# Reordering the second attention: z of later pairs made ahead, values copied by two engines, GpSimd's splits held back at layer norms, the router's choice moved up

## The chip, the cores and the metric

The kernel runs on the 8 cores of one Trainium2 chip, each on 16 of the 128 sequences, without communication between cores. The metric is the device time in microseconds of the slowest core. TensorE (PE) multiplies, VectorE (DVE) and ScalarE (ACT) work on tiles in SBUF and PSUM, GpSimd (POOL) on tiles in SBUF and as issuer of some DMAs, SyncE (SP) issues the other DMAs.

## The reference

Two layers over x of 128 sequences x 64 tokens x 128 features, each a gated cross attention to a context of the same shape, then a gated mixture of experts:

```python
x = x + tanh(g_xattn[0]) * attention0(layernorm(x), ctx)           # 16 heads of 8
x = x + tanh(g_ffn[0])   * moe0(layernorm(x))                      # 32 experts, best 8
x = x + tanh(g_xattn[1]) * attention1(layernorm(x), ctx, mask)     # 16 heads of 64
x = x + tanh(g_ffn[1])   * moe1(layernorm(x))                      # 8 experts, best 2
# attention1: q = z @ Wq.T; k, v = split(ctx @ Wkv.T); softmax(q k.T / 8, masked) v, @ Wout.T + b_out
# moe1: logits = z @ router.T; weights = softmax of the 2 largest;
#       sum over these 2 of weight * (gelu(z @ w1.T + b1) @ w2.T + b2)
```

All is float32. Products that need it are made of three float32r products of a high and a low part of each operand (high x high, high x low, low x high).

## The kernel before

A core has 8 token tiles of 128 tokens (two sequences each). Four stages follow each other: first attention, first experts, second attention (`attention_1`), second experts (`experts_1`). Each stage is a block with one hand-written program per engine; semaphores order the engines, and each engine works through its own list strictly in order.

The second attention goes over four pairs of tiles, i = 0 to 3 (256 tokens each). For a pair TensorE makes the scores of the two halves t = 0, 1 (`score`, lines 1321 and 1331), the output product of the pair before (`output`, L1362 to 1364), queries and keys of the next pair in four chunks each (`make_q`, `make_keys`), the turned probabilities (`turn_probs`, L1341), the product with the values (`weigh_values`, L1353) and the next pair's values in four chunks (`make_values`, L1309 to 1311). Query, key and value chunks go through three PSUM banks in a fixed order; a chunk waits until the chunk three places before it was copied out. In the last pair two of the four values chunks (`V_LATE = 2`) are left for that pair itself.

VectorE takes the maximum and subtracts it (`softmax_shift`, L1155 and L1157), sums the exponentials (`denominators`, L1162 and L1164), copies all values chunks out of PSUM (`keep_values`, L1141), makes the low part of the attention output (`output_low`, L1169), adds the projected output to x (`update`, L1146) and does the layer norms. ScalarE does the exponentials, copies queries, keys and turned probabilities, and makes the high part of the output (`output_high`, L1245). GpSimd multiplies the exponentials by the reciprocal denominators (`normalize`, L1110, four operations a pair) and, between pairs, splits the second experts' weights into high and low parts (`split(k)`, eight chunks: a conversion L1124, a drain, a subtraction L1126), each after a load that it issues itself (L1115); `load(k + 2)` follows `split(k)`. The splits stand after the normalizations: chunks 0 and 1 after pair 0, 2 to 4 after pair 1, 5 to 7 after pair 2.

Queries need z, the normalized x, turned so that features lie on partitions, in a high and a low part: `fa.normalize` (VectorE, L114), `fa.turn_z` (TensorE, L343, into a part of the bank `late`), `fa.high_part` (ScalarE, L350), `fa.low_part` (VectorE, L354). Pairs 0 and 1 have theirs from the stage before. z of pair i + 1 was made at the head of pair i, for i = 1 and 2, between the two halves of scores. The layer norm of tiles 4 to 7 (statistics, `variance`, `scale`: 18 small operations, lines 61 to 104, each group followed by a drain) stands on VectorE after the denominators of pair 0; that of tiles 0 to 3, which feed the second experts, in pair 2.

In pair 3 the router of the second experts is served for the first four tiles (group 0): `f1.normalize` (L114, four operations), `f1.turn_z` (L145), high and low part, `f1.logits` (L162), then on VectorE a copy of the logits (L277), a comparison of all pairs of experts (L182, L183), the counting (`count_before`, L189, L192) and `choose_two`, which gives ScalarE the argument of a tanh. The second group follows in `experts_1`, woven into its loop over 32 chunks q: `f1.low_part` at q = 13, after the `combine` of that step (L1585, L1589), logits at q = 16.

Of the kernel before, what the change touches and what calls it, by code (L numbers as in the profile page):

```python
# [260 lines left out]
class Front1(Front):  # L261
# [13 lines left out]
    def compare_logits(self, dve, n, bank):  # L275
        dve.wait_ge(self.logits_mm, n + 1)
        dve.tensor_copy(self.logit[:, :, :], bank[:, 0:4 * E1].rearrange("p (t e) -> p t e", t=4)).then_inc(self.read_logits, 1)  # L277
        dve.drain()
        self.compare(dve, self.logit[:, :, :])
# [762 lines left out]
V_LATE = 2  # L1042
# [10 lines left out]
def attention_1(nc, s, a):  # L1053
# [6 lines left out]
    with ExitStack() as ctx:  # L1060
# [22 lines left out]
        k_mm, k_ready, v_mm, v_ready = sem("k_mm"), sem("k_ready"), sem("v_mm"), sem("v_ready")  # L1083
# [19 lines left out]
        def _(pool):  # L1103
# [26 lines left out]
            for i in range(N):  # L1130
                normalize(i)
                for k in ((0, 1), (2, 3, 4), (5, 6, 7), ())[i]:
                    split(k)
                    if k + 2 < 8:
                        load(k + 2)

        @block.vector
        def _(dve):
            def keep_values(i, c):
                dve.wait_ge(v_mm, 4 * i + c + 1)  # L1140
                dve.tensor_copy(values[:, c // 2, (c % 2) * 512:(c % 2) * 512 + 512], bank_of(("v", i, c))).then_inc(v_ready, 1)  # L1141
# [37 lines left out]
            for i in range(N):  # L1179
                last = i == N - 1  # L1180
                if 0 < i < N - 1:
                    fa.normalize(dve, i + 1)
                if last:
                    f1.normalize(dve, 0)
                softmax_shift(i, 0)
                if 0 < i < N - 1:
                    fa.low_part(dve, i + 1, turned)
# [5 lines left out]
                if i == 0:  # L1193
                    s.ln.statistics(dve, 4, 4)
                    s.ln.variance(dve, 4, 4)
                    s.ln.scale(dve, 4, 4)
                if last:
                    for c in range(V_LATE, 4):
                        keep_values(i, c)
                    f1.compare_logits(dve, 0, for_experts)  # L1200
                if i > 0:
                    update(i - 1)
                if i == N - 2:
                    s.ln.variance(dve, 0, 4)
                    s.ln.scale(dve, 0, 4)
                if last:
                    f1.count_before(dve)
                    f1.choose_two(dve)
# [5 lines left out]
                else:  # L1214
                    keep_values(i + 1, 0)
                    output_low(i, 0, 0)
                    keep_values(i + 1, 1)
# [6 lines left out]
                    output_low(i, 1, 1)  # L1224

        @block.scalar
        def _(act):
            def keep_keys(i, c):
                act.wait_ge(k_mm, 4 * i + c + 1)
                act.activation(keys[:, 2 * c:2 * c + 2, :], bank_of(("k", i, c)), ACT.Copy, bias=0.0).then_inc(k_ready, 1)  # L1230

# [49 lines left out]

        @block.tensor
        def _(pe):
            def bank_free(chunk):

                at = ORDER.index(chunk)
                if at > 2:
                    kind, i, c = ORDER[at - 3]
                    pe.wait_ge({"q": fa.q_ready, "k": k_ready, "v": v_ready}[kind], 4 * i + c + 1)
# [54 lines left out]
            def weigh_values(i, t):  # L1344
                pe.wait_ge(v_ready, 4 * i + 2 * t + 2)
# [40 lines left out]
            pe.wait_ge(fa.zT_ready, 2)  # L1386
            for i in range(N):
# [4 lines left out]
                if 0 < i < N - 1:  # L1392
                    if i > 1:
                        pe.wait_ge(x_new, i - 1)
                    else:
                        pe.wait_ge(experts_added, 1)
                    fa.turn_z(pe, i + 1, turned)
                if last:
                    pe.wait_ge(v_ready, 4 * i + V_LATE)
                    f1.turn_z(pe, 0, for_experts)  # L1400
                score(i, 1)
                if 0 < i < N - 1:
                    pe.wait_ge(fa.zT_ready, i + 2)
                if i > 0:
                    output(i - 1)
                if last:
                    for c in range(V_LATE, 4):
                        make_values(i, c)
                    turn_y(i - 1)
                    f1.logits(pe, 0, for_experts)  # L1410
                else:
                    for c in range(4):
# [341 lines left out]
```

## Time and profile before

| what | value |
|---|---|
| median of 3 runs | 387.12 us (386.07 to 387.59) |
| the profiled execution, in all | 388.21 us |
| its span on the slowest core (core 3) | 386.3 us |
| spans of the 8 cores | 378.8 to 386.3 us |
| TensorE busy | 327.3 us, 85% of the span |
| VectorE busy | 285.5 us, 74% |
| ScalarE busy | 214.5 us, 56% |
| GpSimd busy | 141.7 us, 37% |
| the second attention on core 3 | 178 to 284 us |

The span reaches from the first to the last instruction of a core; the execution's time holds a little more around it. Busy time counts instructions at work, not waits. The granted clock is the share of TensorE's full 2.4 GHz that it was given; 0.5 is its other level, 1.2 GHz.

### The profile page before, as it was taken

What the parts mean: (1) busy time and instruction counts of PE and PEld (TensorE: products, weight loads), DVE (VectorE), ACT (ScalarE), POOL (GpSimd) and SP (SyncE); (2) the same over time, 40 slices, a digit from 0 to 9 for tenths busy, and PEclk for the clock granted to TensorE, in tenths of its full rate; (3) what the DMA queues carried; (4) which work ended last, traced back from release to release, by engine and by line L of the source; (5) the groups of instructions that cost most, each with busy time, mean ns of one, the idle gap of its engine ahead of it and who ended that gap; (6) DMA issues with size and microseconds to landing.
All of it is one profiled execution on the core that took longest, in us unless ns stands there. A gap on an engine that the chain in (4) does not pass through costs nothing. (4 is left out here: it accounts for less than half of the span.)

```text
span 386.3 us, 7104 instructions; the slowest of 8 cores (378.8 to 386.3 us)
## 1 busy us (share of the span) xinstructions
PE 327.3 (85%) x2682; PEld 262.5 (68%) x2682; DVE 285.5 (74%) x569; ACT 214.5 (56%) x364; POOL 141.7 (37%) x107
## 2 busy tenths in 40 slices
PE   0658987649999999999996998949599899999994
PEld 0447765437786777687774977837488677888883
DVE  2587768887958758744898758898728869777776
ACT  1676775624574543554570653713647667877770
POOL 3477874541544654542093466852200000000000
PEclk9978989588999999999996998968879989999998
DMA  4830412000000000001103012200007000420000
GB/s 121 221 136 7 127 61 68 2 1 3 0 0 3 0 1 2 0 1 61 50 7 105 2 58 67 78 24 0 2 3 218 2 0 1 162 59 28 2 0 27
DMA packets 7569, 16.50 MB, mean 43 GB/s; under 512 B 2016, under 2 KB 2656, under 8 KB 7536
## 3 DMA queue, kind: packets, MB, share of 16 engines
q1 hardware_dynamic: 5952, 11.80, 10.3%
q0 software_dynamic: 1152, 4.19, 3.4%
q8 instruction: 21, 0.34, 0.4%
q10 hardware_dynamic: 432, 0.07, 0.1%
q14 instruction: 12, 0.10, 0.1%
HBM read 15.50 MB, written 0.56 MB: 42 GB/s over the span
## 5 line engine op out<-in xcount | busy, mean ns | idle before, releaser
L915 POOL TENSOR_TENSOR e_hidden_lo<-e_hidden,e_hidden_hi 128x512 fp32r<-128x512 f32 x32 | 41.6, 1301 | 52.7 <-ACT e_hidden_hi L928 52.4
L1548 ACT ACTIVATE e_active<-e_up,b_sb 128x512 f32<-128x512 f32 x64 | 44.1, 693 | 21.3 <-PE e_up L1513 19.3
L1579 DVE TENSOR_TENSOR e_hidden_lo<-e_active,e_hidden_hi 128x512 fp32r<-128x512 f32 x64 | 43.7, 691 | 16.3 <-ACT e_hidden_hi L1539 14.7
L993 DVE TENSOR_TENSOR e_raised<-e_up,e_gated 128x512 f32<-128x512 f32 (+1 forms) x34 | 23.4, 689 | 22.0 <-PE e_up L843 16.6
L938 ACT ACTIVATE e_gated<-e_gate 128x512 f32<-128x512 f32 (+1 forms) x34 | 20.2, 595 | 24.6 <-PE e_gate L843 24.5
L928 ACT ACTIVATE e_hidden_hi<-e_hidden 128x512 fp32r<-128x512 f32 x34 | 21.3, 629 | 19.4 <-DVE e_hidden L975 19.2
L1539 ACT ACTIVATE e_hidden_hi<-e_active 128x512 fp32r<-128x512 f32 x48 | 30.1, 626 | 0.0
L1110 POOL TENSOR_TENSOR a_probs<-a_probs,a_rden 128x512 f32<-128x512 f32 x16 | 16.4, 1048 | 32.0 <-DVE a_rden L1164 32.0
L1511 PE MATMUL e_up<-zT_hi,w_hi 128*128 128x512 f32 x64 | 25.9, 405 | 0.3 <-PEq L1060 0.3
L1512 PE MATMUL e_up<-zT_lo,w_hi 128*128 128x512 f32 x64 | 25.8, 403 | 0.0
L1513 PE MATMUL e_up<-zT_hi,w_lo 128*128 128x512 f32 x64 | 25.7, 402 | 0.0
L717 PE MATMUL a_scores<-a_kz,a_qm 128*128 128x256 f32 x64 | 20.5, 477 | 3.2 <-ACT a_qm L612 3.2
L1261 ACT ACTIVATE a_probs<-a_probs 128x1024 f32<-128x1024 f32 x8 | 8.5, 1061 | 24.0 <-DVE a_probs L1157 24.0
L975 DVE TENSOR_TENSOR e_hidden<-e_spread,e_raised 128x512 f32<-128x512 f32 x32 | 21.8, 680 | 0.0
L463 POOL TENSOR_TENSOR a_probs<-a_probs,a_rden 128x1024 f32<-128x1024 f32 x8 | 15.2, 1902 | 17.2 <-DVE a_rden L534 17.2
L1141 DVE COPY a_values<-a_work 128x512 f32<-128x512 f32 x16 | 10.7, 681 | 11.4 <-PE a_work L1311 11.3
L717 PEld LDWEIGHTS a_scores<-a_kz,a_qm 128*128 128x128 f32 x64 | 14.6, 239 | 6.4 <-ACT a_qm L612 3.9
L841 PE MATMUL e_gate<-zT_hi,w_hi 128*128 128x512 f32 (+1 forms) x34 | 14.4, 422 | 4.6 <-PEq L376 4.6
L1126 POOL TENSOR_TENSOR w_lo<-a_staging,w_hi 128x1024 fp32r<-128x1024 f32 x6 | 14.2, 2371 | 8.4 <-issue 8.4
L468 POOL TENSOR_TENSOR w_lo<-a_staging,w_hi 128x1280 fp32r<-128x1280 f32 x5 | 14.6, 2935 | 0.0
L1331 PEld LDWEIGHTS a_scores<-a_keys,fa_q 64*64 64x64 f32 x512 | 11.6, 182 | 4.3 <-issue 4.3
L1511 PEld LDWEIGHTS e_up<-zT_hi,w_hi 128*128 128x128 f32 x64 | 12.1, 190 | 3.6 <-issue 0.6
(259 smaller groups left out, 993.3 us busy)
## 6 DMA issues: line engine op xcount, KB each, us to landing
a_staging<-in_w_moe POOLq DMA_DIRECT2D x8, 512.0 KB, 3.9
e_spread<-f_rows SPq DMA_DIRECT2D x16, 256.0 KB, 6.5
a_staging<-in_w_moe SPq DMA_DIRECT2D x5, 640.0 KB, 6.6
fa_q<-in_w_attn SPq DMA_DIRECT2D x4, 512.0 KB, 7.3
out<-x_sb SPq DMA_DIRECT2D x2, 256.0 KB, 2.0
x_sb<-in_x SPq DMA_DIRECT2D x1, 384.0 KB, 8.2
ctxT_sb<-in_ctxT SPq DMA_DIRECT2D x1, 384.0 KB, 8.2
a_v_in<-in_v_in SPq DMA_DIRECT2D x1, 320.0 KB, 8.8
```

The lines of the kernel that those rows point to most:

```text
L717: last = pe.matmul(scores[:, t, half, :, b, :], q, kz[:, 2 * t + b, :, :], start=True, stop=True)
L915: pool.tensor_tensor(hidden_lo[:, g % RING, :], hidden[:, g % RING, :], hidden_hi[:, g % RING, :].bitcast(F32), ALU.subtract).then_inc(hid ...
L928: act.activation(hidden_hi[:, g % RING, :], hidden[:, g % RING, :], ACT.Copy, bias=0.0).then_inc(hidden_hi_ready, 1)
L938: act.activation(gated[0:m, g % 2, :], gate[0:m, g % 2, :], ACT.Silu, bias=0.0).then_inc(gated_ready, 1)
L975: dve.tensor_tensor(hidden[:, g % RING, :], spread[:, j % 2, :], raised[:, g % 2, :], ALU.mult).then_inc(hidden_ready, 1)
L993: dve.tensor_tensor(raised[0:m, g % 2, :], up[0:m, g % 2, :], gated[0:m, g % 2, :], ALU.mult).then_inc(raised_ready, 1)
L1511: pe.matmul(up[:, q % 4, :], w_hi, z_hi, start=True, stop=False)
L1512: pe.matmul(up[:, q % 4, :], w_hi, z_lo, start=False, stop=False)
L1513: pe.matmul(up[:, q % 4, :], w_lo, z_hi, start=False, stop=True).then_inc(up_mm, 1)
L1539: act.activation(hidden_hi[:, g % RING, :], active[:, g % 4, :], ACT.Copy, bias=0.0).then_inc(hi_ready, 1)
L1548: act.activation(active[:, q % 4, :], up[:, q % 4, :], ACT.Gelu, bias=s.b1[:, q:q + 1]).then_inc(active_ready, 1)
L1579: dve.tensor_tensor(lo, active[:, g % 4, :], hi.bitcast(F32), ALU.subtract).then_inc(lo_ready, 1)
```

## The change

- z of pair 2 is made in pair 0, right after its layer norm: normalized on VectorE before the output's low parts, turned on TensorE after the second product with values, its high and low parts at the end of the pair. z of pair 3 is made in pair 1, after `update(0)`; TensorE turns it after the keys of pair 2. The halves of scores in pairs 1 and 2 then have no turn between them.
- Values chunks 0 and 1 of pairs 1 to 3 and chunks 2 and 3 of pair 3 are copied by ScalarE; VectorE keeps chunks 2 and 3 of pairs 1 and 2. The semaphore is split in two.
- GpSimd does split 0 before the first normalization, splits 1 and 2 after pair 0, 3 to 5 after pair 1, 6 and 7 after pair 2. Split 1 waits until VectorE has ended the layer norm behind pair 0, split 6 until it has ended the one behind pair 2 (`chained`).
- The router's z is normalized at the end of pair 2; its logits are made ahead of the two late values chunks; comparing, counting and choosing stand ahead of `update(2)`.
- In `experts_1` the low part of the second group's z moves from behind a `combine` to before it.

```diff
+                if k == 1:
+                    pool.wait_ge(chained, 1)
                 if k == 6:
+                    pool.wait_ge(chained, 2)
                     pool.wait_ge(fa.q_mm, 4 * N)
...
-            for i in range(N):
-                normalize(i)
-                for k in ((0, 1), (2, 3, 4), (5, 6, 7), ())[i]:
+            for i in range(-1, N):
+                if i >= 0:
+                    normalize(i)
+                for k in ((0,), (1, 2), (3, 4, 5), (6, 7), ())[i + 1]:
...
@@ vector, for i in range(N)
-                if 0 < i < N - 1:
-                    fa.normalize(dve, i + 1)
-                if last:
-                    f1.normalize(dve, 0)
                 softmax_shift(i, 0)
-                if 0 < i < N - 1:
-                    fa.low_part(dve, i + 1, turned)
                 softmax_shift(i, 1)
...
                     s.ln.scale(dve, 4, 4)
+                    dve.drain().then_inc(chained, 1)
                 if last:
-                    for c in range(V_LATE, 4):
-                        keep_values(i, c)
-                    f1.compare_logits(dve, 0, for_experts)
+                    f1.copy_logits(dve, 0, for_experts)
+                    f1.compare_logits(dve)
+                    f1.count_before(dve)
+                    f1.choose_two(dve)
                 if i > 0:
                     update(i - 1)
                 if i == N - 2:
                     s.ln.variance(dve, 0, 4)
                     s.ln.scale(dve, 0, 4)
+                    dve.drain().then_inc(chained, 1)
+                if i == 1:
+                    fa.normalize(dve, 3)
+                if i == 1:
+                    fa.low_part(dve, 3, turned)
                 if last:
-                    f1.count_before(dve)
-                    f1.choose_two(dve)
...
                 else:
-                    keep_values(i + 1, 0)
+                    if i == 0:
+                        fa.normalize(dve, 2)
                     output_low(i, 0, 0)
-                    keep_values(i + 1, 1)
...
                     output_low(i, 1, 1)
+                    if i == 0:
+                        fa.low_part(dve, 2, turned)
+                    if i == N - 2:
+                        f1.normalize(dve, 0)
@@ scalar
-                if 0 < i < N - 1:
-                    fa.high_part(act, i + 1, turned)
...
+                if i == 1:
+                    fa.high_part(act, 3, turned)
+                if last:
+                    for c in range(V_LATE, 4):
+                        keep_values(i, c)
                 for t in range(2):
                     keep_turned(i, t)
                 output_high(i, 0)
                 if last:
                     f1.tanh(act, 0)
+                if not last:
+                    keep_values(i + 1, 0)
+                    keep_values(i + 1, 1)
                 output_high(i, 1)
+                if i == 0:
+                    fa.high_part(act, 2, turned)
@@ tensor
                 score(i, 0)
-                if 0 < i < N - 1:
-                    if i > 1:
-                        pe.wait_ge(x_new, i - 1)
-                    else:
-                        pe.wait_ge(experts_added, 1)
-                    fa.turn_z(pe, i + 1, turned)
...
                 if last:
+                    f1.logits(pe, 0, for_experts)
                     for c in range(V_LATE, 4):
                         make_values(i, c)
                     turn_y(i - 1)
-                    f1.logits(pe, 0, for_experts)
...
+                if i == 1:
+                    pe.wait_ge(x_new, 1)
+                    fa.turn_z(pe, 3, turned)
                 turn_probs(i, 0)
...
                 weigh_values(i, 1)
+                if i == 0:
+                    pe.wait_ge(experts_added, 1)
+                    fa.turn_z(pe, 2, turned)
@@ experts_1, vector
                     low(g)
+                    if g == 13:
+                        f1.low_part(dve, 1, turned[:, :])
                     if g % 4 == 1 and g > 8:
                         combine(g // 4 - 2)
...
-                        if q == 13:
-                            f1.low_part(dve, 1, turned[:, :])
```

## Rows read from the trace of the kernel before

**Rows 1.** Busy time by stage, last stretch of the second attention; columns above it.
```profile
core 3: us, PE busy (x) PEld busy (x) DVE busy (x) ACT busy (x) POOL busy (x), PEclk, DMA share, GB/s
...
257.00:284.00 27.00, 20.80 (x332) 18.27 (x326) 19.07 (x33) 9.74 (x16) 5.85 (x5) 0.75 0.01 1
```

**Rows 2.** TensorE's waits, 178 to 285 us: us in total, times, longest.
```profile
PE a_scores L1321 <- DVE a_o_lo L1169: 4.6, 2, 4.0
PE a_work L1309 <- DVE a_values L1141: 2.8, 1, 2.8
...
PE late L343 <- DVE fa_z L114: 1.8, 1, 1.8
```

**Rows 3.** VectorE in order of time: start us, us, engine, line, operation.
```profile
75.37 3.07 DVE L182 TENSOR_TENSOR larger<-f_groups 128x256 f32<-128x256 f32 x1
...
198.86 2.23 DVE L92 TENSOR_SCALAR ln_rstd<-ln_var 128x4 int32<-128x4 int32 x1
...
204.30 0.16 DVE L102 TENSOR_TENSOR ln_step<-ln_step,ln_var 128x4 f32<-128x4 f32 x1
204.54 0.16 DVE L104 SCALAR_TENSOR_TENSOR ln_rstd<-ln_step,ln_rstd 128x4 f32<-128x4 f32 x1
...
252.42 0.16 DVE L104 SCALAR_TENSOR_TENSOR ln_rstd<-ln_step,ln_rstd 128x4 f32<-128x4 f32 x1
...
254.46 1.88 DVE L1169 TENSOR_TENSOR a_o_lo<-a_scores,a_o_hi 128x512 fp32r<-128x512 f32 x3
256.25 3.22 DVE L114 TENSOR_SCALAR z<-x_sb,ln_mean,ln_rstd 128x128 f32<-128x128 f32 x4
...
267.94 0.25 DVE L1164 RECIPROCAL a_rden<-a_den 128x16 f32<-128x16 f32 x1
```

**Rows 4.** GpSimd in order of time; brackets: idle before, and its releaser.
```profile
75.27 5.92 POOL L468 TENSOR_TENSOR w_lo<-a_staging,w_hi 128x1280 fp32r<-128x1280 f32 x2
...
198.69 2.38 POOL L1126 TENSOR_TENSOR w_lo<-a_staging,w_hi 128x1024 fp32r<-128x1024 f32 x1 [0.32 <-issue]
...
201.96 1.05 POOL L1124 CAST w_hi<-a_staging 128x1024 fp32r<-128x1024 f32 x1
...
240.60 4.05 POOL L1110 TENSOR_TENSOR a_probs<-a_probs,a_rden 128x512 f32<-128x512 f32 x4 [0.51 <-DVE a_rden L1164]
```

**Rows 5.** GpSimd's waits, 178 to 285 us: total, times, longest.
```profile
POOL a_probs L1110 <- DVE a_rden L1164: 32.0, 4, 12.6
POOL w_lo L1126 <- issue: 8.4, 6, 3.0
```

**Rows 6.** The page's groups of instructions: busy, mean ns of one, idle before.
```profile
L1155 DVE TENSOR_REDUCE a_top<-a_scores 128x16 f32<-128x1024 f32 x8 | 9.8, 1221 | 3.5 <-PE a_scores L1331 3.5
```

**Rows 7.** TensorE in order of time, second attention.
```profile
187.35 1.16 PE L1331 MATMUL a_scores<-a_keys,fa_q 64*64 64x64 f32 x64
...
193.42 0.38 PE L1298 MATMUL a_work<-cT_hi,attn_hi 128*128 128x256 f32 x1 [0.76 <-ACT fa_q L368]
...
213.56 0.39 PE L1362 MATMUL late<-a_o_hi,attn_hi 128*128 128x256 f32 x1
...
236.32 0.51 PE L1362 MATMUL late<-a_o_hi,attn_hi 128*128 128x256 f32 x1
...
247.41 1.16 PE L1353 MATMUL a_scores<-a_pT,a_values 64*64 64x64 f32 x64 [0.30 <-ACT a_pT L1237]
...
255.29 1.19 PE L1321 MATMUL a_scores<-mask_add,pick 128*128 128x512 f32 x2 [4.03 <-DVE a_o_lo L1169]
...
261.50 1.99 PE L1331 MATMUL a_scores<-a_keys,fa_q 64*64 64x64 f32 x64
```

**Rows 8.** VectorE and TensorE in the second experts, in order of time.
```profile
304.90 0.75 DVE L1585 SCALAR_TENSOR_TENSOR e_part<-e_out_e,b_sb,e_spread 128x512 f32<-128x512 f32 x1
...
306.35 0.69 DVE L155 TENSOR_TENSOR zT_lo<-late,zT_hi 128x512 fp32r<-128x512 f32 x1
...
307.09 1.06 PE L162 MATMUL late<-f_router,zT 128*128 128x8 f32 x8 [1.60 <-DVE zT_lo L155]
...
308.33 0.63 PE L1512 MATMUL e_up<-zT_lo,w_hi 128*128 128x512 f32 x1
```

More of the change, by code:

```diff
@@ L273, in __init__, with copy_logits @@
         self.weights_stored = ctx.enter_context(nc.semaphore("f1_weights_stored"))
-    def compare_logits(self, dve, n, bank):
+    def copy_logits(self, dve, n, bank):
         dve.wait_ge(self.logits_mm, n + 1)
@@ L278, in compare_logits @@
         dve.drain()
+    def compare_logits(self, dve):
         self.compare(dve, self.logit[:, :, :])
@@ L1081, in attention_1 @@
         out_sum, turned = late[:, 0:2 * P], late[:, 2 * P:4 * P]
-        k_mm, k_ready, v_mm, v_ready = sem("k_mm"), sem("k_ready"), sem("v_mm"), sem("v_ready")
+        k_mm, k_ready, v_mm = sem("k_mm"), sem("k_ready"), sem("v_mm")
+        v_ready = [sem("v_ready_even"), sem("v_ready_odd")]
+        chained = sem("chained")
         scores_mm, shifted, exped, den_ready, normed = (sem("scores_mm"), sem("shifted"), sem("exped"),
@@ L1140, in keep_values @@
                 dve.wait_ge(v_mm, 4 * i + c + 1)
-                dve.tensor_copy(values[:, c // 2, (c % 2) * 512:(c % 2) * 512 + 512], bank_of(("v", i, c))).then_inc(v_ready, 1)
+                dve.tensor_copy(values[:, c // 2, (c % 2) * 512:(c % 2) * 512 + 512],
+                                bank_of(("v", i, c))).then_inc(v_ready[c // 2], 1)
             def update(k):
@@ L1230, in keep_keys, with keep_values @@
                 act.activation(keys[:, 2 * c:2 * c + 2, :], bank_of(("k", i, c)), ACT.Copy, bias=0.0).then_inc(k_ready, 1)
+            def keep_values(i, c):
+                act.wait_ge(v_mm, 4 * i + c + 1)
+                act.activation(values[:, c // 2, (c % 2) * 512:(c % 2) * 512 + 512], bank_of(("v", i, c)), ACT.Copy,
+                               bias=0.0).then_inc(v_ready[c // 2], 1)
             def keep_turned(i, t):
@@ L1288, in bank_free @@
                     kind, i, c = ORDER[at - 3]
-                    pe.wait_ge({"q": fa.q_ready, "k": k_ready, "v": v_ready}[kind], 4 * i + c + 1)
+                    if kind == "v":
+                        pe.wait_ge(v_ready[c // 2], 2 * i + c % 2 + 1)
+                    else:
+                        pe.wait_ge(fa.q_ready if kind == "q" else k_ready, 4 * i + c + 1)
             def make_keys(i, c):
@@ L1344, in weigh_values @@
             def weigh_values(i, t):
-                pe.wait_ge(v_ready, 4 * i + 2 * t + 2)
+                pe.wait_ge(v_ready[t], 2 * i + 2)
                 pe.wait_ge(pT_ready, 4 * i + 2 * t + 2)
@@ L1385, in _ @@
                     turn_experts()
-            pe.wait_ge(fa.zT_ready, 2)
             for i in range(N):
@@ L1409, in _ @@
                     turn_y(i - 1)
-                    f1.logits(pe, 0, for_experts)
                 else:
+                    pe.wait_ge(fa.zT_ready, i + 2)
                     for c in range(4):
@@ L1417, in _ @@
                         make_keys(i + 1, c)
+                if i == 1:
+                    pe.wait_ge(x_new, 1)
+                    fa.turn_z(pe, 3, turned)
                 turn_probs(i, 0)
@@ L1611, in _ @@
                             f1.normalize(dve, 1)
-                        if q == 13:
-                            f1.low_part(dve, 1, turned[:, :])
                         if q == 16:
-                            f1.compare_logits(dve, 1, turned[:, :])
+                            f1.copy_logits(dve, 1, turned[:, :])
+                            f1.compare_logits(dve)
                         if q == 17:
```

5 lines of the change are left out of this document (2 added, 3 removed).

## Prediction

> **What bounds the kernel now.** The time is that of the slowest core, and that core's trace is the one I read. The profiled execution took 388.21 us in all, 1.9 us more than its span; the median of the runs is 387.12, so the sum below is made against 388.21 and the result then moved down by 1.1 us. I read four views in this order. First the table of busy time by stage. The second attention runs from 178 to 284.4 us, and in its last stretch TensorE is busy 20.8 of 27 us at a granted clock of 0.75, while VectorE, ScalarE and GpSimd are not full either [rows 1]. So this stage is bound by waits, and the waits also pull TensorE from its 2.4 GHz level to 1.2 GHz. After it the last expert stage runs TensorE nearly without gaps to its end, so a microsecond won before it reaches the end whole.
>
> Second, TensorE's waits in the stage: the longest end on VectorE [rows 2]. There are 4.6 us for the low parts of the attention output, 2.8 for a values copy, 1.8 for a normalized z. Third, VectorE's own sequence shows why it is late: the layer norm's tiny operations take 0.16 us alone and up to 2.23 us at other times [rows 3]. Fourth, GpSimd beside it: the 2.23 us operation, started at 198.86, ends at 201.09, and the GpSimd operation that ran meanwhile ends at 201.07 [rows 4]. The clearest case is in the first attention: a comparison started at 75.37 took 3.07 us and ended at 78.44; GpSimd's two operations of 2.96 us each change over at 78.23 [rows 3, 4]. A VectorE operation with its operands in SBUF waits until the running GpSimd operation is over. The subtractions that read PSUM don't show it (0.63 us each beside GpSimd [rows 3]).
>
> The page SBUF — State Buffer of the Trainium skill (its section on the shared port pair) says this as a rule: VectorE with two SBUF inputs or in a two-port mode, and GpSimd, lock a shared pair for whole instructions, and the loser blocks fully. The trace agrees, with 3.07 us for the comparison.
>
> **The change, step by step** (times on the old trace's scale). *Layer norm behind pair 0.* Old end 204.70 [rows 3]. GpSimd's normalization still covers its first three operations, to 197.4; after that GpSimd now waits for the chain. The 15 operations left follow each other at 0.24 us (204.30 to 204.54 [rows 3]), so the chain ends at 197.4 + 3.6 = 201.0: 3.7 us earlier. Behind it stand z of pair 2 (two operations, one of them behind GpSimd's 1.05 us conversion [rows 4]: 202.4), four output subtractions and two values copies at 0.63, to 206.1. TensorE then has only the second half of scores, about 1.7 us at the high clock (a group of 1.16 us [rows 7] and two mask matmuls of some 0.3). The output product starts at 207.85, before at 213.56 [rows 7]: **5.7 us**. Some 2.8 of these are the clock: at the low level a half of scores takes 1.99 + 1.2 us instead of 1.7 [rows 7], and both were run so. The values copies that move to ScalarE, eight of 16 at some 0.6 us, hide in its idle time: it is busy 9.7 of 27 us in the last stretch [rows 1]. Without that cover they would cost 1.2 us a pair.
>
> TensorE waits about 0.6 us for z(2). I keep the high clock there, because a wait of 0.76 us was followed by matmuls at the high level, 0.38 us and less [rows 7].
>
> *Pair 1.* VectorE is free at 206.45, after the low part of z(2). A pass over a half's 1,024 columns takes 1.22 us [rows 6]; two passes for each of two halves and 1.45 for the first denominator release GpSimd at 212.8. TensorE: output product to 210.8, three of four query chunks to 212.9, a wait of 0.6 us for the fourth (ScalarE frees its bank after its second exponential), then a turn, and keys to 217.2. z(3) is normalized between GpSimd's pieces and is there by then; its turn adds 0.3 to TensorE, and its high part 0.4 to ScalarE, which keeps pace. From the turned probabilities (217.6) the rest of the pair runs without a wait, 7.2 us, and in pair 2 the old turn of z with its waits is gone: both halves of scores run at the high level and the output product starts at 228.3, before at 236.3 [rows 7]: **8.0 us** by here.
>
> *GpSimd in pair 1 becomes the tight engine.* Between two normalizations it has three splits with their loads. A split right after a load waits inside, ahead of its subtraction: 8.4 us in six such waits, the longest 3.0 [rows 5]; three follow no load and are short like the 0.32 [rows 4], so the others average 2.5. Such a split costs 1.05 + 2.5 + 2.36 and 0.9 for the next load's issue, 6.8 us; the first needs 4.5. The normalization ends at 217.1, so the next one starts at 217.1 + 4.5 + 2 x 6.8 = 235.2, while its denominators are ready at 232.9: 2.3 us late. Before, they just met (0.51 us of idle ahead of 240.60 [rows 4]). Query and key products hide most of it, to 237.3; GpSimd's four pieces end at 239.3, the turns at 240.05, and the first product with values starts at 240.15, before at 247.41 [rows 7]: **7.25 us**, 0.75 given back.
>
> *Layer norm behind pair 2.* It starts at 235.6 and now runs into the late normalization, to 239.3; about six of its 18 operations get through at the changes between GpSimd's pieces, the rest need 12 x 0.24. It ends near 242.5, before at 252.58 [rows 3].
>
> *The router's z.* The second release of GpSimd starts splits 6 and 7 at once: 1.05 + 0.2 + 2.36, twice, 7.2 us in a row. The four operations for z come behind four output subtractions, at 245.7. As with the comparison at 75.37, one VectorE operation gets in at each change of GpSimd's operations; so the fourth ends when GpSimd is through, at 250.5. By the other bound, that all four pass at the first change, z is there at 247.4. The nearest row is the old z, 3.22 us for four, held by one operation to its end [rows 3]; there GpSimd had nothing more queued, here it has two. I take 250.5, against 259.47 before: **9.0 us**. TensorE idles from 245.6, so its clock falls as before and the second half of scores is as slow as before [rows 7].
>
> *Last pair.* From its scores on (263.5 before [rows 7]) to the last low part VectorE leads. It loses two values copies (1.2 us), but compares and chooses during GpSimd's normalization, which follows the denominators of 268.2 [rows 3] for 4.1 us: three blocked operations where there were two, about 0.9 more. Net **0.3**; bounds 0 and 1.2. The router's logits move ahead of two values chunks and wait 0.3 us for the low part; the turns that follow wait for GpSimd anyway, so nothing. The first split, moved ahead of all pairs, costs nothing: GpSimd idled up to 12.6 us before a normalization, the first [rows 5]. Without that cover it would cost 4.5.
>
> *Experts.* TensorE idles 1.60 us before the second group's logits, then runs 8 matmuls at the low level, 0.43 apart instead of 0.23 [rows 8]. The low part moves ahead of a combine that took 304.90 to 306.35, 1.45 us [rows 8]; the bank that this combine frees is wanted some 2 us after it comes free. Gain 1.45 + 1.55 = **3.0**; if VectorE, which falls behind there, takes the clock's part back, 1.5.
>
> Sum: 9.0 + 0.3 + 3.0 = 12.3 us; 388.2 - 12.3 = 375.9 for this execution, 374.8 for the median.
>
> By the skill's lock rule (SBUF — State Buffer, the shared port pair) the change puts the router's z where it must lose: by that rule z comes at 250.5, without it at 247.4, and the sums would be 12.3 and 15.4 us.
>
> **Rivals.** *Bigger* (chance 0.20): z passes between the splits. For it: GpSimd drains for some 0.2 us between conversion and subtraction, room for more than one operation. z at 247.4 gives 3.1 us more: 371.7. *The clock falls at the new short waits* (0.18): z(2), the fourth query chunk, GpSimd's pieced release in pair 2. A fall costs 1.4 us for each half of scores, some 3 us as between pairs 0 and 1. Against it: the 0.76 us wait. One or two falls, 4.5 us: 379.3. *The freed time comes to nothing* (0.04): the end would have to follow another engine, and only VectorE in the experts comes near; it would have to hold 12 us: 387. *Slower* (0.04): the held-back splits are paid for by the normalizations. GpSimd is one queue; a split that waits for the chain stands in front of the next normalization. If each wait after a load were some 8 us rather than 2.5 (three of these splits lie ahead of a normalization), 16.5 us would come on a path that has 12.3 to give: 391. It decides from 6.6 us each; the trace's widest is 3.0.
>
> **How the numbers follow.** The forecast holds 0.54, with its own range 372.5 to 377.6 (z between its bounds by a third, experts 1.5 to 3, last pair 0 to 1.2, a short fall of the clock). The range for 8 in 10 reaches into both neighbours: 370.5 to 380.5. About 0.5%, 1.9 us, can be told from no change; all cases but the last two are beyond it: faster 0.92, same 0.04, slower 0.04.
>
> **What would show it.** Right: no layer-norm operation over 1.1 us behind pair 0; output products starting 5 to 6 us earlier in pair 1 and 8 in pair 2; GpSimd's third normalization starting 2 to 3 us after its denominators; the router's z stretched over splits 6 and 7; TensorE's longest wait in front of that z; no wait over 0.4 us before the second logits. It would be wrong if the first chain ended later than 202, if the score matmuls of pairs 1 and 2 showed the 1.99 us groups, or if TensorE stalled on a bank that ScalarE's copies free late.

## The result, and the profile after

| | before | changed |
|---|---|---|
| median, us | 387.25 (386.07 to 387.59, 4 runs) | 374.49 (373.91 to 374.76, 4 runs) |
| ratio, 95% interval | | 0.968 [0.9661, 0.9699] |
| profiled execution, us | 388.21 | 374.76 |
| second attention, key product to first `e_up`: slowest core; median of 8 cores | 105.8; 103.6 | 96.9; 94.4 |
| second experts, first to last `e_up`: same core; median | 90.2; 89.6 | 87.1; 87.15 |

12.8 us came off, where 12.3 were forecast. In four of the experiments below one execution ran at a lower granted clock on the cores of one die; the medians hold it, the ratios don't. In the profiled executions the 13.45 us are 8.9 in the second attention, 3.1 in the second experts and 1.4 ahead of both: the second attention began that much earlier on the core that was slowest after (core 1) than on the one that was slowest before (core 3). To set a time of core 1 beside one of [rows 1 to 8], add 1.4.

The page of the changed kernel, its span and busy times:

```profile
span 373.0 us, 7109 instructions; the slowest of 8 cores (369.3 to 373.0 us)
...
PE 319.7 (86%) x2682; PEld 257.1 (69%) x2682; DVE 278.7 (75%) x561; ACT 218.3 (59%) x372; POOL 142.1 (38%) x107
```

Its last stretch of the attention, by the table of stages (columns as in [rows 1]); below it TensorE's waits, 176 to 285 us, as in [rows 2]:

```profile
245.00:272.00 27.00, 18.29 (x330) 15.98 (x330) 21.52 (x33) 10.91 (x18) 9.33 (x7) 0.82 0.00 1
```

```profile
PE a_work L145 <- DVE z L114: 4.1, 1, 4.1
PE a_scores L1369 <- POOL a_probs L1114: 2.3, 6, 0.5
PE late L1390 <- DVE a_o_lo L1178: 2.1, 1, 2.1
PE late L345 <- DVE fa_z L114: 1.6, 2, 1.1
PE a_scores L1349 <- DVE a_o_lo L1178: 1.2, 3, 0.6
PE a_scores L1381 <- issue: 1.2, 1, 1.2
```

The stage is still bound by waits: TensorE is busy 18.29 of 27 us at a clock of 0.82. But the waits of [rows 2] are gone or short, 4.0 for a low part and 2.8 for a values copy among them. One long wait is left, for the router's z.

VectorE in order of time, with the rows that answer to [rows 3]:

```profile
194.04 0.95 DVE L67 TENSOR_TENSOR ln_mean<-ln_stats 128x4 f32<-128x4 f32 x1
...
199.11 0.16 DVE L104 SCALAR_TENSOR_TENSOR ln_rstd<-ln_step,ln_rstd 128x4 f32<-128x4 f32 x1
199.44 1.34 DVE L114 TENSOR_SCALAR fa_z<-x_sb,ln_mean,ln_rstd 128x128 f32<-128x128 f32 x2 [0.17 <-issue]
...
213.96 2.79 DVE L114 TENSOR_SCALAR fa_z<-x_sb,ln_mean,ln_rstd 128x128 f32<-128x128 f32 x2
...
235.57 3.76 DVE L67 TENSOR_TENSOR ln_mean<-ln_stats 128x4 f32<-128x4 f32 x1
...
242.62 0.16 DVE L104 SCALAR_TENSOR_TENSOR ln_rstd<-ln_step,ln_rstd 128x4 f32<-128x4 f32 x1
...
245.69 4.46 DVE L114 TENSOR_SCALAR z<-x_sb,ln_mean,ln_rstd 128x128 f32<-128x128 f32 x4
```

GpSimd beside it, as in [rows 4]:

```profile
199.41 1.04 POOL L1131 CAST w_hi<-a_staging 128x1024 fp32r<-128x1024 f32 x1 [3.44 <-DVEq L1200]
...
211.37 4.05 POOL L1114 TENSOR_TENSOR a_probs<-a_probs,a_rden 128x512 f32<-128x512 f32 x4
...
225.52 2.36 POOL L1133 TENSOR_TENSOR w_lo<-a_staging,w_hi 128x1024 fp32r<-128x1024 f32 x1 [4.60 <-issue]
...
235.26 4.04 POOL L1114 TENSOR_TENSOR a_probs<-a_probs,a_rden 128x512 f32<-128x512 f32 x4
242.92 1.04 POOL L1131 CAST attn_hi<-a_staging 128x1024 fp32r<-128x1024 f32 x1 [3.62 <-DVEq L1211]
...
247.69 2.38 POOL L1133 TENSOR_TENSOR attn_lo<-a_staging,attn_hi 128x1024 fp32r<-128x1024 f32 x1 [0.15 <-issue]
```

Read the two together. GpSimd idles until the first layer norm is over (199.27) and until the second is over (242.78). Behind pair 0 no operation of the chain takes over 1.01 us. Behind pair 2 the first operation that GpSimd can block, started at 235.57, ends at 239.33, with the fourth piece of the normalization (239.30). The router's z, started at 245.69, ends at 250.15, just behind the last subtraction of the splits (250.07).

TensorE in order of time, as in [rows 7, 8]:

```profile
206.36 0.38 PE L1390 MATMUL late<-a_o_hi,attn_hi 128*128 128x256 f32 x1
...
216.89 0.41 PE L345 MATMUL late<-ident_sb,fa_z 128*128 128x128 f32 x2 [1.14 <-DVE fa_z L114]
217.13 1.91 PE L1369 MATMUL a_scores<-ident_sb,a_probs 128*128 128x128 f32 x16
...
228.14 0.39 PE L1390 MATMUL late<-a_o_hi,attn_hi 128*128 128x256 f32 x1
...
239.94 1.16 PE L1381 MATMUL a_scores<-a_pT,a_values 64*64 64x64 f32 x64
...
250.30 1.08 PE L145 MATMUL a_work<-ident_sb,z 128*128 128x128 f32 x4 [4.13 <-DVE z L114]
...
252.17 1.99 PE L1359 MATMUL a_scores<-a_keys,fa_q 64*64 64x64 f32 x64
...
267.25 0.27 PE L1381 MATMUL a_scores<-a_pT,a_values 64*64 64x64 f32 x2 [1.17 <-issue]
269.63 0.55 PE L1390 MATMUL late<-a_o_hi,attn_hi 128*128 128x256 f32 x1 [2.10 <-DVE a_o_lo L1178]
...
272.54 0.36 PE L1391 MATMUL late<-a_o_lo,attn_hi 128*128 128x256 f32 x1
272.74 0.28 PE L1392 MATMUL late<-a_o_hi,attn_lo 128*128 128x256 f32 x1
...
295.25 1.06 PE L162 MATMUL late<-f_router,zT 128*128 128x8 f32 x8
```

The output products start at 206.36 and 228.14 (213.56 and 236.32 in [rows 7]), no group of scores in pairs 1 and 2 takes more than 1.16 us, on any of the eight cores, and the second group's logits start after 0.09 us, which was 1.60 in [rows 8].

Core 1 was an unlucky one. On the other seven cores z(3) was through in 1.46 to 1.48 us instead of 2.79, and GpSimd's longest wait after a load between pairs 1 and 2 was 2.3 to 2.8 instead of 4.60. Their attention took 93.7 to 94.8 us, core 1's 96.9.

### The profile page after: what moved, and what is told of

Same layout as the page of the kernel before. It is cut to its first block and busy times, and to the rows that moved or that the text cites. A ratio compares the mean times of both kernels' runs of the same rounds, so it can differ in the third digit from the quotient of the medians.

```text
span 373.0 us, 7109 instructions; the slowest of 8 cores (369.3 to 373.0 us)
## 1 busy us (share of the span) xinstructions
PE 319.7 (86%) x2682; PEld 257.1 (69%) x2682; DVE 278.7 (75%) x561; ACT 218.3 (59%) x372; POOL 142.1 (38%) x107
## 5 line engine op out<-in xcount | busy, mean ns | idle before, releaser
L870 PE MATMUL e_spread<-weightsT,pick 128*128 128x512 f32 x32 | 13.3, 417 | 1.4 <-DVE e_hidden L977 1.4
L860 PE MATMUL late<-e_hidden_hi,w_hi 128*128 128x512 f32 (+1 forms) x34 | 13.9, 410 | 0.2 <-DVE e_hidden_lo L1036 0.2
```

## The experiments

Twelve kernels ran, in three sets of four, in the order of the table; the kernels of a set share their runs of the kernel before. "Against the changed kernel" is the difference of the two ratios (0.968 for the changed kernel) times 387 us. The interval of such a difference is some 1.1 us to either side in the second set and 1.6 to 2.0 in the first and the third, and smaller differences are not told apart from nothing. The last column is the median core's second attention in the profiled execution (103.6 us before, 94.4 in the changed kernel).

One thing differs between the sets that no edit explains. From 8 to 20 us behind the start of the second experts TensorE of the first two sets had a granted clock of 0.82 to 0.87 on cores 0 to 3 and of 0.91 to 1.00 on cores 4 to 7, though it was at work without a gap; before, in the changed kernel and in the third set it was 1.00 on all cores. Where the experts' code is that of the changed kernel, their stage took 87.7 to 87.85 us on the median core in those two sets, against 87.15.

| kernel | median, us | ratio [95% interval] | against the changed kernel, us | median core's attention, us |
|---|---|---|---|---|
| low part in the experts back | 376.03 | 0.9726 [0.9688, 0.9763] | +1.8 | 94.9 |
| splits not held | 383.40 | 0.9909 [0.9873, 0.9944] | +8.9 | 102.6 |
| all values copied by VectorE | 376.19 | 0.9728 [0.9687, 0.977] | +1.9 | 96.1 |
| router's z ahead of the second release | 370.46 | 0.9577 [0.9534, 0.9621] | -4.0 | 89.9 |
| loads on SyncE | 373.65 | 0.9657 [0.9637, 0.9678] | -0.9 | 91.6 |
| these two, first release behind z(2) | 370.26 | 0.9588 [0.9569, 0.9607] | -3.6 | 88.5 |
| z of pairs 2, 3 at its old place | 376.96 | 0.9755 [0.9734, 0.9776] | +2.9 | 95.6 |
| kernel before, splits held only | 378.56 | 0.9801 [0.9779, 0.9823] | +4.7 | 96.3 |
| choice at its old place | 373.27 | 0.9673 [0.9632, 0.9713] | -0.3 | 93.6 |
| first hold only | 377.13 | 0.9774 [0.9732, 0.9816] | +3.6 | 97.1 |
| second hold only | 380.23 | 0.9863 [0.9813, 0.9912] | +7.1 | 101.0 |
| both releases behind z, loads on GpSimd | 371.04 | 0.9618 [0.957, 0.9666] | -2.4 | 90.9 |

**The holds.** Taken away together, one at a time, and put alone into the kernel before (its `split`, with the two drains on VectorE and the new order of splits).

```diff
-                if k == 1:
-                    pool.wait_ge(chained, 1)
                 if k == 6:
-                    pool.wait_ge(chained, 2)
```

> The changed kernel, but GpSimd's splits 1 and 6 don't wait for the layer norms. Theory: split 1 runs into the chain behind pair 0, which ends some 4 us later; TensorE waits for the output's low parts and its clock falls (2.8 us); GpSimd is then on time in pair 2 (0.75 us back), and splits 6 and 7 run beside the chain instead of beside the router's z (some 1.6 us back): plus 4.5 us, 379. Rival, that GpSimd's backlog is what costs: without the holding the kernel is as fast or faster, 372 to 374.5.

> The changed kernel with the second hold taken away: GpSimd's splits of the attention weights wait for the layer norm behind pair 0 alone. Theory (with neither hold the kernel was slower by 9.1; of that some 5.5 were TensorE's longer wait for z(2), which this kernel keeps off, and the rest, 3 to 4, the stretched chain behind pair 2 less the router's z that is then not blocked): slower than the changed kernel by 3 to 4, about 378 (ratio about 0.977). Rival (what the second hold takes off the chain behind pair 2 it gives back at the router's z, which took 4.46 us in the changed kernel): within 0.7 of the changed kernel.

> The changed kernel with the first hold taken away: the splits run through the layer norm behind pair 0, and wait for the one behind pair 2. Theory (the chain behind pair 0 ends some 4 us later, TensorE waits some 5.5 us longer for z(2) and its clock falls with it): slower than the changed kernel by 5 to 6, about 380 (ratio about 0.982). Rival (the splits done early leave GpSimd free at pair 1's normalization, so that half is given back): slower by 3 or less.

> The kernel before with one edit alone: GpSimd's splits of the attention weights in the new order and held back at the layer norms; z, the values' copies, the router's choice and the low part of the experts' input as before. Theory (the chains behind pairs 0 and 2 and the router's z are freed of GpSimd, and that is worth about half the gain by itself): faster by about 6, 381 (ratio about 0.984). Rival (holding back and z ahead need each other, since without z ahead TensorE's clock falls behind pair 0 all the same): within 2 of the kernel before, 385 or more.

Without either hold 8.9 us of the 12.4 are lost, twice what was expected. VectorE's rows without the holds, the longest behind pairs 0 and 2, and TensorE's two longest waits:

```profile
197.25 2.40 DVE L75 SCALAR_TENSOR_TENSOR ln_var<-ln_rstd,ln_var 128x4 f32<-128x4 f32 x1
200.24 1.35 DVE L100 SCALAR_TENSOR_TENSOR ln_step<-ln_rstd 128x4 f32<-128x4 f32 x1
203.66 2.64 DVE L114 TENSOR_SCALAR fa_z<-x_sb,ln_mean,ln_rstd 128x128 f32<-128x128 f32 x2 [0.17 <-issue]
...
240.93 3.99 DVE L67 TENSOR_TENSOR ln_mean<-ln_stats 128x4 f32<-128x4 f32 x1
245.15 2.38 DVE L71 TENSOR_SCALAR ln_mean<-ln_mean 128x4 f32<-128x4 f32 x1
247.51 1.00 DVE L73 TENSOR_SCALAR ln_var<-ln_var 128x4 f32<-128x4 f32 x1
248.86 2.15 DVE L92 TENSOR_SCALAR ln_rstd<-ln_var 128x4 int32<-128x4 int32 x1
```

```profile
PE a_scores L1346 <- DVE a_o_lo L1175: 6.9, 2, 6.6
PE late L345 <- DVE fa_z L114: 5.9, 1, 5.9
```

The 2.38, 1.00 and 2.15 us are GpSimd's subtraction, conversion and subtraction, seen from VectorE. Each hold takes away one of the two waits: with the first alone TensorE waits 6.6 us for the low part behind pair 2 and 0.5 for z(2); with the second alone, 5.9 for z(2). Leaving off the second costs 3.6 us and leaving off the first 7.1, near the 3 to 4 and 5 to 6 expected. The rival for the second hold, that its gain is given back at the router's z, falls: without it z takes 1.11 us instead of 4.46, and the kernel is 3.6 slower all the same. Alone in the kernel before, the holds, with the new order of splits that no run parts from them, give 7.7 us (ratio 0.9801) where 6 were expected, so they don't need z ahead. All the rest without them gives 3.5 (ratio 0.9909). On the median core the attention's 9.2 us are 7.3 for the holds by themselves, and for the rest 1.0 without the holds and 1.9 with them; whether z ahead by itself needs the holds is not shown.

**z at its old place** between the halves of scores, with the holds.

```diff
+                if 0 < i < N - 1:
+                    fa.normalize(dve, i + 1)
...
-                if i == 1:
-                    fa.normalize(dve, 3)
```

> The changed kernel with the z of pairs 2 and 3 back between the halves of the scores of the pair ahead, GpSimd still held back. Theory (z ahead takes away TensorE's wait of 1.8 us before z(3) and keeps its clock up, worth about 3, less the waits of 0.5 and 1.1 us that it brings): slower than the changed kernel by 3 to 5, about 378 (ratio about 0.977). Rival (the holding back alone does it, and where z stands is worth nothing): within 0.7 of the changed kernel.

2.9 us slower, at the lower edge. On all eight cores TensorE waits 1.89 to 1.99 us between the halves in pair 1; on three of them, the slowest among these, the group of scores behind that wait takes 1.94 to 1.99 us instead of 1.16. The median core's attention is only 1.2 longer. So z ahead is worth between 1 and 3, by the wait and, on some cores, the clock.

**Values copied by VectorE alone**, again.

```diff
+                    keep_values(i + 1, 0)
                     output_low(i, 0, 0)
+                    keep_values(i + 1, 1)
```

> The changed kernel, but VectorE copies all values chunks, at their old places. Theory: two copies of 0.6 us more stand ahead of the output's low parts in pairs 0 and 1 (1.2 us each, on the path there), nothing in pair 2, where z waits for GpSimd anyway, and 1.2 us in the last pair: plus 2 to 3.5 us, 377. Rival, that the copies are hidden wherever they stand: below plus 0.7.

1.9 us slower, on the theory's edge, and 1.7 in the median core's attention: TensorE waits 3.0 us in all for low parts in front of scores, 1.2 in the changed kernel.

**The router's choice** back behind `update(2)`.

```diff
+                if i > 0:
+                    update(i - 1)
                 if last:
                     f1.count_before(dve)
                     f1.choose_two(dve)
-                if i > 0:
-                    update(i - 1)
```

> The changed kernel with the router's count and choice back behind the update of pair 2. Theory (the tail of the last pair hangs on ScalarE's high part and on TensorE, and not on VectorE, so the moved choice is off the path): within 0.7 of the changed kernel, 374.5. Rival (VectorE leads the last pair, as the prediction had it): slower by 0.5 to 1.2.

No difference. The counting operation (L189), 1.11 us beside the normalization when it was moved up, takes 0.41 at its old place, and on core 0 the time from the start of that normalization to the last low part is 10.24 us against 10.30. At the old place VectorE waits 0.34 to 0.75 us for ScalarE's high part on seven cores; in the changed kernel it goes from the logits' copy to the last low part without a wait over 0.15 us on seven. So the theory's half about ScalarE holds for this run and not for the changed kernel: the two engines end the pair almost together, and the moved choice earns nothing.

**The low part in the experts** behind the `combine` again.

```diff
-                    if g == 13:
-                        f1.low_part(dve, 1, turned[:, :])
                     if g % 4 == 1 and g > 8:
                         combine(g // 4 - 2)
...
+                        if q == 13:
+                            f1.low_part(dve, 1, turned[:, :])
```

> The changed kernel with one part undone: in the second experts the low part of the second group's z stands behind the combine again. Theory of the prediction: TensorE waits 1.6 us for it and then runs some 8 matmuls at the low clock, so 3.0 to 3.3 us come back: 377.6 us, ratio to the kernel before 0.976. Rival, that VectorE is the tight engine there and gave only the wait: 1.5 us, 376.0. Rival, that the part was hidden: 374.5.

```profile
296.30 1.23 PE L162 MATMUL late<-f_router,zT 128*128 128x8 f32 x8 [0.63 <-DVE zT_lo L155]
```

1.8 us slower, between theory and rival, by little more than the interval. The wait that comes back is 0.63 us on cores 0 to 3 (the line is TensorE's of core 2) and 1.23 to 1.28 on the others, not 1.60. It was 1.58 to 1.62 on all eight cores before, and is 0.09 to 0.15 in the changed kernel. The difference comes with the set and not with the edit: with the splits held only, whose experts are those of the kernel before, the waits are 0.63 and 1.25 to 1.29 too. In both kernels TensorE ran at the lower clock just ahead of these logits. So this run doesn't price the edit at the clock of the kernel before.

**The router's z ahead of the second release**: the drain that releases split 6 moved behind `f1.normalize`.

```diff
                     s.ln.scale(dve, 0, 4)
-                    dve.drain().then_inc(chained, 1)
...
                     if i == N - 2:
                         f1.normalize(dve, 0)
+                        dve.drain().then_inc(chained, 1)
```

> The changed kernel, but splits 6 and 7 wait until the router's z is normalized too. Theory of the shared port: the four operations for z take 1.1 instead of 4.46 us, TensorE waits 0.6 instead of 4.1 us and keeps its high clock for the second half of scores (1.4 us more): minus 4.7 us, 369.8, ratio 0.955; GpSimd's splits end before the last normalization is due. Rival, that the gap moves to the next wait (the softmax, or GpSimd late for the last normalization): less than 1 us, 373.5 or more.

```profile
244.40 1.11 DVE L114 TENSOR_SCALAR z<-x_sb,ln_mean,ln_rstd 128x128 f32<-128x128 f32 x4
```

```profile
245.62 1.04 POOL L1131 CAST attn_hi<-a_staging 128x1024 fp32r<-128x1024 f32 x1 [7.61 <-DVEq L1236]
...
250.42 2.37 POOL L1133 TENSOR_TENSOR attn_lo<-a_staging,attn_hi 128x1024 fp32r<-128x1024 f32 x1 [0.16 <-issue]
252.80 4.41 POOL L1114 TENSOR_TENSOR a_probs<-a_probs,a_rden 128x512 f32<-128x512 f32 x4
```

4.0 us faster, where the theory had 4.7 and the rival less than 1. VectorE's z takes 1.11 us, TensorE's wait for it is 0.9 and no group of scores is slow. GpSimd's splits end at 252.79, just when the last normalization can start.

**GpSimd's loads.** First the loads alone moved to SyncE's queue; then with the router's z ahead and the first release moved behind z(2); then both releases so, with the loads on GpSimd.

```diff
+        @block.sync
+        def _(sp):
+            for k in range(8):
+                if k > 1:
+                    sp.wait_ge(w_split, k - 1)
+                sp.dma_start(staging[:, k % 2, :], a["w_moe1"][:, k * 1024:(k + 1) * 1024]).then_inc(w_loaded[k % 2], 16)
```

> The changed kernel with the loads of w_moe1 issued by SyncE's queue instead of GpSimd's, so that GpSimd's splits have no load ahead of them. Theory (GpSimd's waits after these issues, up to 4.60 us in the changed kernel, make the second attention's normalization of pair 2 2.6 us late, and this lateness goes on through the product with values and the chain behind it): the normalization starts with its denominators, the chain behind pair 2 ends some 2.5 us earlier, and the time falls by 2 to 2.5, to about 372.2 (ratio about 0.962). Rival (the lateness is hidden behind another wait, or the transfers arrive later than needed): 0.5 us or less, 374 or more.

> The loads of w_moe1 on SyncE's queue, the router's z ahead of the second release of GpSimd's splits, and the first release put behind z(2). Theory (each takes a wait of its own off the same chain: 3.9 us measured for the router's z, some 2 for the late normalization less what the former has already gained, 0.5 for TensorE's wait for z(2)): 368.5 to 369 (ratio about 0.953). Rival (once the splits start later, GpSimd is late again at the normalization and the gap only moves): 370 or more, no better than the router's z alone.

> The changed kernel with both releases of the splits moved behind the scaled rows, of z(2) and of the router's z, and the loads of w_moe1 left on GpSimd's queue. Theory (TensorE's wait of 0.5 us for z(2) goes, beside the 3.9 measured for the router's z): 370, ratio 0.956, no slower than the version that has the loads on SyncE's queue as well (0.959), whose loads then earn nothing that the time shows. Rival (the later first release makes GpSimd's waits after its loads fall at the normalization of pair 2 by as much more): 371 or more.

VectorE, GpSimd with the loads on SyncE:

```profile
233.91 0.19 DVE L67 TENSOR_TENSOR ln_mean<-ln_stats 128x4 f32<-128x4 f32 x1
```

```profile
231.03 4.06 POOL L1121 TENSOR_TENSOR a_probs<-a_probs,a_rden 128x512 f32<-128x512 f32 x4 [5.06 <-DVE a_rden L1178]
```

The mechanism is as the theory has it: GpSimd waits for denominators instead of being late, the normalization is ahead of the layer norm, whose L67 takes 0.18 to 0.24 us on all eight cores instead of 2.6 to 3.8, and the attention's median is 91.6 us instead of 94.4. The time followed only in part, by 0.9, between theory and rival and within the interval. Some 0.7 of the other 2 us stand in the experts (87.85 us against 87.15), at the clock of this set; where the rest went these runs don't settle. The Trainium skill, page SBUF — State Buffer (section on SBUF's two separate sides), says that a DMA issued by GpSimd can be held up by VectorE's lock on the shared port, and one issued by SyncE not. The trace agrees that the waits after a load are gone with SyncE (0.14 us each). That VectorE's lock causes GpSimd's own wait no run here shows: inside the 4.60 us wait VectorE idles for 1.64.

The last two came out as their rivals had it (370 or more, 371 or more), and show the gap move. With the releases behind z(2) and the loads on GpSimd, z(2) takes 0.60 us instead of 1.34. But z(3) then comes 0.5 us sooner (35.9 us after the start of the stage instead of 36.45) to a normalization that starts as before (33.65 to 33.9 us on six cores, 34.35 and 34.5 on two), and is held over its last pieces and the conversion behind it, on all eight cores, for 3.07 to 3.93 us. VectorE, and TensorE's wait for it:

```profile
215.12 3.32 DVE L114 TENSOR_SCALAR fa_z<-x_sb,ln_mean,ln_rstd 128x128 f32<-128x128 f32 x2
```

```profile
PE late L345 <- DVE fa_z L114: 1.7, 1, 1.7
```

The medians of the attention are 89.9 us (router's z ahead alone), 88.5 (with the loads on SyncE) and 90.9 (loads on GpSimd, later release), but the three times, 370.3 to 371.0, overlap in their intervals. All three hold the router's z ahead of the second release; what they add to it is not told apart from nothing.

## Why the prediction came out, and where it missed

Times on the scale of the kernel before (measured ones are core 1's, moved by 1.4):

| step | predicted | measured |
|---|---|---|
| end of the chain behind pair 0 | 201.0 | 200.7 |
| TensorE's wait for z(2); clock kept | 0.6; yes | 0.47; yes |
| output product in pair 1 | 207.85 | 207.8 |
| z(3) | no wait | 1.14 on the slowest core, none on seven |
| first turned probabilities of pair 1 | 217.6 | 218.5 |
| output product in pair 2 | 228.3 | 229.5 |
| GpSimd's longest wait after a load | 3.0 | 4.60 |
| start of the normalization of pair 2; behind its denominators | 235.2; 2.3 | 236.7; 2.6 (235.26 against 232.63) |
| product with values in pair 2 | 240.15 | 241.3 |
| end of the chain behind pair 2 | 242.5 | 244.2 |
| end of the router's z | 250.5 | 251.55 |
| last pair, gain | 0.3 | 0; on the other cores 0.2 to 0.3 |
| second experts, gain | 3.0 | 3.1 from core 3 to core 1; median core 2.5 |

*Held.* The first chain, the output product of pair 1 and the clock there were right within 0.2 us; so was the shape of the rest: GpSimd late at the third normalization, z stretched over both splits, TensorE's longest wait in front of it. By the lock rule of the Trainium skill (SBUF — State Buffer, the shared port pair) an operation that finds the pair taken waits for the other's end. The trace agrees: the last operation of z ended at 250.15, the last subtraction at 250.07. The rival that z passes between the splits fell, and with z ahead of the release 4.0 us came back, where the prediction had put 3.1 between its bounds.

*Missed: "z(3) is normalized between GpSimd's pieces and is there by then".* On core 1 z(3) was not let in before GpSimd's next conversion was over, and TensorE waited 1.14 us; the turned probabilities and the output product of pair 2 came 0.9 and 1.2 us late. On the other cores, where the normalization began at the same time (33.77 to 33.85 us after the start of the stage), it got in at a change. The wait was in the end covered by the next miss.

*Mis-sized: GpSimd's waits after a load, "the trace's widest is 3.0".* Core 1 had one of 4.60, so its normalization of pair 2 began 1.5 us later than forecast, and with it the product with values (1.15), the chain (1.7) and the router's z (1.05). On the other cores this normalization began 55.4 to 55.9 us after the start of the stage, on core 1 57.74; that is 2.2 of the 2.4 us by which its attention was longer than theirs. The forecast had taken an average of the waits, and the slowest core sets the time.

*Missed: "about six of its 18 operations get through at the changes between GpSimd's pieces".* None that GpSimd can block did: L67 was held 3.76 us, to the end of the last piece, and 2.62 to 3.17 on the other cores, to the same end. This cost some 0.3 us of the chain: it ended 3.5 us behind the normalization instead of 3.2. Little came of it, since the third low part behind it waited 0.25 us for ScalarE all the same.

*"VectorE leads" in the last pair, 0.3: held on seven cores, not on core 1.* From the end of the last scores (254.16) to the last low part (269.48) it took 15.3 us there, as before: the last two products with values wait 1.17 us for no releaser the profile shows, ScalarE's high part stands behind them, and VectorE waits 0.25 us for that. On the other cores it took 15.0 to 15.1 us, and VectorE had no such wait. The choice is not what earned this, as putting it back cost nothing.

*The experts: 3.0 came out in size.* Core 1 after gained 3.1 on core 3 before, the median core 2.5. The wait of 1.60 us was on all eight cores; the clock fall behind it, the other half of the term, on six: there the granted clock was 0.75 to 0.91 from 20 to 30 us after the start of the stage, on cores 4 and 6 it was 1.00, and their stage took 88.6 and 88.0 us instead of 89.6 to 90.3. Undoing the edit cost only 1.8 us (1.35 in the stage, against the other kernels of its set), at the lower clock of that set, so how much of the 2.5 is this edit's and what the others add is open.

*Luck in the total.* The last output product took 4.8 us from its start to the first `e_up` (269.63 to 274.39), on core 3 before 5.8: its matmuls come back from 0.41 to 0.28 us at 272.7, where on core 3 they were 0.41 to the end. That is no gain of the change: over the eight cores it took 3.4 to 5.8 us before and 4.65 to 4.9 after, with medians of 4.75 and 4.9. Nor is the 1.4 us ahead of the stage. The router's z gained 7.9 of the 9.0 forecast, the last pair nothing of 0.3; with this 1.0 the attention's sum, 8.9 against 9.3, is nearer than its steps, and with the 1.4 the total is. By medians of the eight cores z came 8.9 us earlier in the stage (79.35 to 70.45), and the two stages gained 9.2 and 2.5.

## What to carry to other kernels

Where two engines block each other, put the work without a deadline behind the chain with one by an explicit release, and set the release behind the last blockable operation of that chain: here the second release came four operations too early, and that cost 4.0 us. A held-back engine's queue must be followed to its next deadline, with the scatter of its waits over all cores, since the slowest core counts: one wait of 4.60 instead of 2.4 us made core 1 the last. Price each edit by undoing it alone, and compare runs whose granted clock is the same in the stage: the holds gave 7.7 us by themselves, while the other edits together gave 3.5 without them, and the price of the low part was blurred by a clock of 0.82 to 0.87 ahead of it.

## What the runs showed of the hardware

- A blocked VectorE operation doesn't get in at every change of GpSimd's operations. Behind pair 0 L67 got in after 0.95 us, at a change between two pieces of the normalization; behind pair 2 it was held over all the pieces left (3.76 us), and without the holds over the conversion that followed too (3.99). At the change from a conversion to its subtraction, with some 0.2 us of idle GpSimd, operations did get in: without the holds one blocked operation each took 2.38, 1.00 and 2.15 us, a single operation of GpSimd.
- With z(3) the moment of its start parts the two cases. In the eleven kernels in which it meets the normalization, it got in at the end of the third piece on all 79 cores on which it started 0.645 us or more into that piece. On the nine on which it started earlier (0.57 us on core 1 of the changed kernel; all eight cores with both releases behind z and the loads on GpSimd) it was held to the end of the next conversion. L67 doesn't follow this, and why is open.
- The prediction's sentence that a VectorE operation with its operands in SBUF waits for GpSimd's is too wide: the sum over 128x1024 exponentials in SBUF (L1171) took 1.16 us while a subtraction of GpSimd's splits ran all along (232.55 to 233.71), and 1.21 us where GpSimd idled (190.30).
- TensorE's granted clock can be lowered without a wait: it was 0.82, between its two levels, on core 2 of the kernel with the low part back, from 282 to 294 us, with TensorE busy all the 12 us. Its 512-column matmuls took 0.43 us there and followed each other at 0.26, against 0.39 to 0.40 and 0.23 at full clock.
- GpSimd's wait between conversion and subtraction after it issued a load scatters from core to core, 2.2 to 4.60 us in the changed kernel's pair 1 to 2, and is 0.22 where no load was issued ahead.
- The wait of 1.17 us inside the last product with values has no releaser in the records. It is 1.21 us in the kernel before, and 0.6 to 1.3 us on the slowest core of every experiment; on three other cores of the changed kernel it is missing.
